# Order of the softmax work and of the value split in two attention layers of a fused kernel

**Trace summary.** One profiled execution on the slowest core, in us unless ns is written; L12 is line 12 of the kernel. 1 busy time (PEld: TensorE's weight loads), 2 busy tenths in 40 slices (PEclk: granted clock), 3 DMA queues, 4 the chain that ended last, 5 costly groups with the idle time before them and its releaser, 6 DMA issues. The chain is left out here.

```text
span 3835.5 us, 51359 instructions
## 1 busy us (share of the span) xinstructions
PE 3421.5 (89%) x16992; PEld 2625.8 (68%) x16992; DVE 2030.5 (53%) x3313; ACT 1240.1 (32%) x2647; POOL 1025.9 (27%) x793
## 2 busy tenths in 40 slices
PE   5999789999967869999999999968699999999977
PEld 4888544444436558887888888756588888888744
DVE  6444488888736544455544554454544444444453
ACT  2222255555522112333332332311223333333311
POOL 1333123333310223133232323223422221222120
PEclk8999899999988979999999999989799999999966
DMA  4333400000001011111111111000211111111001
GB/s 139 98 97 95 133 12 16 11 11 16 11 6 66 36 42 33 43 36 46 36 30 44 36 46 31 19 9 3 61 36 55 46 36 54 46 45 45 14 15 44
DMA packets 168740, 162.92 MB, mean 42 GB/s; under 512 B 10576, under 2 KB 142288, under 8 KB 162144
## 3 DMA queue, kind: packets, MB, share of 16 engines
q1 hardware_dynamic: 168672, 162.07, 13.8%
HBM read 123.24 MB, written 38.80 MB: 42 GB/s over the span
## 5 line engine op out<-in xcount | busy, mean ns | idle before, releaser
L843 DVE TENSOR_TENSOR X<-X,at_ps_wo 128x512 f32<-128x512 f32 x256 | 175.8, 687 | 813.9 <-PE at_ps_wo L731 813.9
L731 PE MATMUL at_ps_wo<-at_wo_hi,at_ot_hi 128*128 128x512 f32 x1024 | 434.0, 424 | 82.7 <-DVE at_ot_lo L831 82.7
L675 PE MATMUL at_ps_q<-at_xt_hi,at_wq_hi 128*128 128x512 f32 x1024 | 426.9, 417 | 19.0 <-POOL at_wq_lo L633 19.0
L788 ACT CAST at_ot_hi<-at_ps_pv 128x512 fp32r<-128x512 f32 x256 | 150.1, 586 | 876.6 <-PE at_ps_pv L718 876.3
L675 PE MATMUL at_ps_q<-at_xt_lo,at_wq_hi 128*128 128x512 f32 x1024 | 405.0, 396 | 0.0
L675 PE MATMUL at_ps_q<-at_xt_hi,at_wq_lo 128*128 128x512 f32 x1024 | 404.5, 395 | 0.0
L731 PE MATMUL at_ps_wo<-at_wo_hi,at_ot_lo 128*128 128x512 f32 x1024 | 404.3, 395 | 0.0
L731 PE MATMUL at_ps_wo<-at_wo_lo,at_ot_hi 128*128 128x512 f32 x1024 | 403.4, 394 | 0.0
L653 POOL TENSOR_TENSOR at_prob<-at_prob,at_rc 128x1024 f32<-128x1024 f32 x64 | 121.9, 1904 | 878.0 <-DVE at_rc L871 878.0
L695 PE MATMUL at_ps_sc<-at_k,at_q 128*128 128x64 f32 x2048 | 353.6, 278 | 1.7 <-ACT at_q L776 1.7
L695 PEld LDWEIGHTS at_ps_sc<-at_k,at_q 128*128 128x128 f32 x2048 | 306.2, 193 | 21.0 <-ACT at_q L776 2.9
(11 more groups left out here) (274 smaller groups left out, 7022.3 us busy)
## 6 DMA issues: line engine op xcount, KB each, us to landing
at_v_raw<-v_scratch SPq DMA_DIRECT2D x256, 128.0 KB, 3.0
v_scratch<-kv_vsb SPq DMA_DIRECT2D x32, 512.0 KB, 3.6
kT_scratch<-kv_kts SPq DMA_DIRECT2D x32, 512.0 KB, 4.1
at_wq_raw<-wq_dram SPq DMA_DIRECT2D x16, 1024.0 KB, 5.0
at_k<-kT_scratch SPq DMA_DIRECT2D x64, 256.0 KB, 2.7
at_wo_raw<-wo_dram SPq DMA_DIRECT2D x16, 1024.0 KB, 5.4
kv_kts<-wkv_dram SPq DMA_DIRECT2D x4, 1024.0 KB, 5.8
kv_ct<-ctxT_dram SPq DMA_DIRECT2D x16, 256.0 KB, 4.4
```

Source lines behind the costliest of these rows:

```text
L675: mm = nc.tensor.matmul(q_ps[h % 2][:, :, :], w[:, r, h, :], x[:, r, 512 * (j % SLOTS):512 * (j % SLOTS) + 512], start=r == 0 and i == 0, ...
L731: mm = nc.tensor.matmul(wo_ps[:, :], x[:, t % 2, h, :], w[:, h, :], start=h == 0 and i == 0, stop=h == GROUP - 1 and i == 2)
L788: nc.scalar.copy(by_sequence(ot_hi, t), pv_of_tile).then_inc(s["othi"], 1)
L843: nc.vector.tensor_tensor(tile, tile, wo_ps[:, :], ALU.add).then_inc(s["xacc"], 1)
```

**Timings so far.**

| what | before |
|---|---|
| median of 3 runs | 3827.22 us |
| lowest and highest | 3825.28, 3828.12 us |
| span of the profiled execution | 3835.5 us |
| TensorE busy in that span | 3421.5 us (89%) |
| VectorE, ScalarE, GpSimd busy | 2030.5, 1240.1, 1025.9 us |
| granted TensorE clock, 1500 to 2500 us (most of the rms layer) | 0.99 |
| granted TensorE clock, 2750 to 3700 us (fourth attention) | 0.98 |

**Computes.**

```python
def _L2_xattn_ref(hidden_states, cross_attention_states, attention_mask, Wq, Wk, Wv, Wo, q_norm_w, k_norm_w):
    H, KVH, HD = (32, 8, 128)
    q = (hidden_states @ Wq.T).reshape(bsz, q_len, H, HD).transpose(0, 2, 1, 3)
    k = (cross_attention_states @ Wk.T).reshape(bsz, kv_len, KVH, HD).transpose(0, 2, 1, 3)
    v = (cross_attention_states @ Wv.T).reshape(bsz, kv_len, KVH, HD).transpose(0, 2, 1, 3)
    q = _rmsnorm(q, q_norm_w)
    k = _rmsnorm(jnp.repeat(k, 4, axis=1), k_norm_w)
    v = jnp.repeat(v, 4, axis=1)
    scores = jnp.einsum('bhqd,bhkd->bhqk', q, k) * scale + attention_mask
    probs = jax.nn.softmax(scores, axis=-1)
    out = jnp.einsum('bhqk,bhkd->bhqd', probs, v)
    return out.transpose(0, 2, 1, 3).reshape(bsz, q_len, H * HD) @ Wo.T
...
    x = x + _L2_xattn_ref(_layernorm(x), ctx_4096, mask, ...)
    x = x + _L2_ffn_ref(_layernorm(x), ...)
    x = x + _L3_xattn_ref(_layernorm(x), ctx_4096, ...)   # the same with biases, no rmsnorm, no mask
    x = x + _L3_ffn_ref(_layernorm(x), ...)
```

**Modification.** On GpSimd, in both layers, the split of the values of slot m-1 moves behind the multiplication of the probabilities by the reciprocal. In the rms layer alone VectorE's softmax is cut in three: scaling and mask stay at t = 0, maximum and shift go to t = 1, sum and reciprocal from t = 1 to t = 2, each ahead of or behind the accumulation of its tile as before; and ScalarE issues the exponential behind the rounding of the queries of t = 1 instead of ahead of it. In the fourth attention those stay where they were. No operation is added or taken away.

```diff
@@ -647,10 +647,10 @@
                     if rms:
                         pool.wait_ge(s["rvar"], m)
                         nc.gpsimd.tensor_tensor(rr[:, :], rv[:, :], c.neghalf[:, :], ALU.pow).then_inc(s["rinv"], 1)
-                    split_v(m - 1, j - 1)
                     pool.wait_ge(s["rcp"], m)
                     half = prob[:, (j - 1) % 2, :, :]
                     nc.gpsimd.tensor_tensor(half, half, over_keys(rc[:, :]), ALU.mult).then_inc(s["prob"], 1)
+                    split_v(m - 1, j - 1)
                 if j == SLOTS - 1 and not isinstance(g, int):
                     c.wait_alone("pool", pool, s["wq_in"], (g + 1) * 16 + 16)
                     for h in range(GROUP):
@@ -787,6 +787,11 @@
                 act.wait_ge(s["wo"], at("wo", m * TPS + t - 1))
                 nc.scalar.copy(by_sequence(ot_hi, t), pv_of_tile).then_inc(s["othi"], 1)
 
+            def exponential(m, j):
+                act.wait_ge(s["shift"], at("shift", m))
+                half = prob[:, (j - 1) % 2, :, :]
+                nc.scalar.activation(half, half, ACT.Exp, scale=1.0 if rms else SCALE).then_inc(s["exp"], 1)
+
             def wo_rounded(g, m):
                 act.wait_ge(s["wo_in"], g * 16 + 16)
                 act.wait_ge(s["wo"], at("wo", m * TPS))
@@ -804,12 +809,12 @@
                             pt_rounded(m - 2, t + 1)
                     if soft and t == TPS - 1:
                         pt_rounded(m - 1, 0)
-                    if soft and t == 1:
-                        act.wait_ge(s["shift"], at("shift", m))
-                        half = prob[:, (j - 1) % 2, :, :]
-                        nc.scalar.activation(half, half, ACT.Exp, scale=1.0 if rms else SCALE).then_inc(s["exp"], 1)
+                    if soft and t == 1 and not rms:
+                        exponential(m, j)
                     if new:
                         q_rounded(m, g, j, t)
+                    if soft and t == 1 and rms:
+                        exponential(m, j)
 
             act.sem_inc(s["q"], LEAD["q"])
             if rms:
@@ -842,19 +847,22 @@
                 tile = c.X[:, TPS * j + t, :]
                 nc.vector.tensor_tensor(tile, tile, wo_ps[:, :], ALU.add).then_inc(s["xacc"], 1)
 
-            def softmax_shift(m, j):
-
-
+            def softmax_logits(m, j):
                 half = prob[:, j % 2, :, :]
                 dve.wait_ge(s["sc"], at("sc", m + 1))
+                dve.wait_ge(s["rinv"], m + 1)
+                nc.vector.scalar_tensor_tensor(half, sc_ps[:, :, :], SCALE, over_keys(rr[:, :]), ALU.mult, ALU.mult)\
+                  .then_inc(s["raw"], 1)
+                dve.wait_ge(s["raw"], at("raw", m + 1))
+                nc.vector.tensor_tensor(half, half, mask[:, :].unsqueeze(1).to_broadcast([P, CMB, S]), ALU.add)\
+                  .then_inc(s["masked"], 1)
+
+            def softmax_shift(m, j):
+                half = prob[:, j % 2, :, :]
                 if rms:
-                    dve.wait_ge(s["rinv"], m + 1)
-                    nc.vector.scalar_tensor_tensor(half, sc_ps[:, :, :], SCALE, over_keys(rr[:, :]), ALU.mult, ALU.mult)\
-                      .then_inc(s["raw"], 1)
-                    dve.wait_ge(s["raw"], at("raw", m + 1))
-                    nc.vector.tensor_tensor(half, half, mask[:, :].unsqueeze(1).to_broadcast([P, CMB, S]), ALU.add)\
-                      .then_inc(s["masked"], 1)
                     dve.wait_ge(s["masked"], m + 1)
+                else:
+                    dve.wait_ge(s["sc"], at("sc", m + 1))
                 source = half if rms else sc_ps[:, :, :]
                 nc.vector.reduce_max(mx[:, :], source, AX.X).then_inc(s["max"], 1)
                 dve.wait_ge(s["max"], m + 1)
@@ -883,11 +891,13 @@
                             pt_rest(m - 2, t + 1)
                     if soft and t == TPS - 1:
                         pt_rest(m - 1, 0)
-                    if soft and t == 0:
+                    if soft and rms and t == 0:
+                        softmax_logits(m - 1, j - 1)
+                    if soft and t == rms:
                         softmax_shift(m - 1, j - 1)
                     if old:
                         accumulate(m - 2, j - 2, t)
-                    if soft and t == 1:
+                    if soft and t == 1 + rms:
                         softmax_sum(m - 1, j - 1)
 
             for x in ("raw", "shift", "ptlo", "otlo", "xacc"):
```

More of the change, by code:

```diff
@@ L843, in accumulate @@
                 nc.vector.tensor_tensor(tile, tile, wo_ps[:, :], ALU.add).then_inc(s["xacc"], 1)
+            def softmax_logits(m, j):
[7 more added lines that the diff above has]
+                  .then_inc(s["masked"], 1)
             def softmax_shift(m, j):
                 half = prob[:, j % 2, :, :]
-                dve.wait_ge(s["sc"], at("sc", m + 1))
                 if rms:
-                    dve.wait_ge(s["rinv"], m + 1)
-                    nc.vector.scalar_tensor_tensor(half, sc_ps[:, :, :], SCALE, over_keys(rr[:, :]), ALU.mult, ALU.mult)\
-                      .then_inc(s["raw"], 1)
-                    dve.wait_ge(s["raw"], at("raw", m + 1))
-                    nc.vector.tensor_tensor(half, half, mask[:, :].unsqueeze(1).to_broadcast([P, CMB, S]), ALU.add)\
-                      .then_inc(s["masked"], 1)
                     dve.wait_ge(s["masked"], m + 1)
+                else:
+                    dve.wait_ge(s["sc"], at("sc", m + 1))
                 source = half if rms else sc_ps[:, :, :]
```

**Outcome.** Change in run time: +1.6%.

The changed kernel took 3890.36 us (3881.61 to 3901.80, four launches) beside 3827.67 us before; the ratio is 1.0161, with a 95% interval of 1.014 to 1.0181. It is slower, by 62.7 us where +24 us had been forecast.

A forecast was written before the change was run, and what follows sets the result against it. TensorE was taken to bound both attention layers; 66 us of waits removed and 90 us added, with no change in the other layer, gave +24 us, 3851 us. Range 3838 to 3866; slower 0.87.

The forecast's parts named there:

- The wait at t = 1 for the low half of the outputs goes, 66 us.: Rms layer, tile 1: TensorE's idle of about 2.2 us a slot disappears, 30 x 2.2 = 66 us saved.
- The sum behind tile 2's accumulation exposes 3.0 us a slot, 90 us.: Rms layer: TensorE waits for the new probabilities before their transposes, 30 x 3.0 = 90 us added.
- The later splits of values and weights cost nothing.: Value split needed only next slot; weight splits end some 2 us into it, inside VectorE's slack; other layer: no change.
- The sum of the waits is the change of the time.: Whole kernel: 66 us of waits removed and 90 us added give +24 us, 3851 us.
- The other outcome that had been weighed: Rms layer: tile 2's chain mostly hides behind queued scores and values, under 1.5 us a slot exposed, about 3805 us; faster 0.07.

**Why the direction was right and the size wrong.**

The main cause of the slowdown: the sum and the reciprocal of the softmax were put behind tile 2's accumulation in VectorE's queue. TensorE then stands idle for 2.81 us in each of 30 slots ahead of the transposes of the new probabilities (88.0 us with one more wait behind these slots), and in nearly all of them its granted clock falls to 0.50 in the idle time, which costs another 2.5 us a slot. With these two instructions ahead of the accumulation the kernel took 3743.7 us instead of 3890.4: 146.6 us less, where the wait itself was 88.0 us.

Step by step:

- "The wait at t = 1 for the low half of the outputs goes, 66 us." It held, with a size that was 9 us too large. The wait fell from 72.2 to 9.4 us in the layer, and from 57.0 us to nothing in the thirty slots: only every fourth slot had waited 2.1 to 2.2 us, nearly all others 1.8 to 1.9 us. The reason held as well: the mask addition had been held up by GpSimd's split, which ran beside it; 3.06 us in the mean before, 1.23 us after, and 1.23 us too with GpSimd's edit alone. That edit alone took the wait in the thirty slots from 57.0 to 4.8 us and the kernel from 3827.2 to 3759.5 us, so moving the maximum and the shift added little to it. In the trace before, the addition began 0.8 us behind the start of the split and ended 1.1 us behind its end, almost its whole length alone. The Trainium skill, SBUF — State Buffer, section "SBUF: two separate sides", says that a VectorE operation with two SBUF inputs and a GpSimd operation that reads SBUF exclude each other, the later one blocking wholly; the traces agree, with these numbers.
- "The sum behind tile 2's accumulation exposes 3.0 us a slot, 90 us." It held: 2.81 us a slot, 84.2 us in the thirty slots. The chain from accumulation to multiplication took 4.09 us in both traces, and how little TensorE had queued beside it could be read from the order of its instructions.
- "The later splits of values and weights cost nothing." It held: no wait for them grew in the rms layer. In the other layer TensorE's wait for the low halves is 10.5 us in both traces.
- "The sum of the waits is the change of the time." This is the step that failed: what TensorE's clock costs behind the new wait was left out of the sum. Exchanging the waits made a slot 0.7 us longer (from 34.4 us, the mean before where the clock had not fallen, to 35.1 us, the length with the wait filled by products that nobody reads), 21 us over 30 slots. That this is near the 24 forecast is in part luck, as both waits had been taken some 6 to 9 us too large. The clock made 28 of the slots 2.5 us longer again (35.1 to 37.5 us), 69 us. The first of the thirty was 4 us longer (39.05 us), in part by a low clock from the start of the layer, for with the wait filled it still took 37.16 us. Four slots in which the clock had fallen before give 6 us back: 21 + 69 + 4 - 6 = 88 us, beside 88.4 us measured over those 30 slots.

The rest of the way to the total: the first slot, which has no tile accumulation to stand behind, was 5.8 us shorter, and the program outside these slots was some 18 us shorter in this pair of profiled executions. 88 - 6 - 18 = 64 us, where the spans differ by 64.6 us. Of the 18 us, 6.6 us lie between the last of these slots and the first output projection of the fourth attention. They seem to belong to the change, for that stretch took 270.4 to 271.8 us in the three kernels with VectorE's new order and 275.4 to 277.4 us in the three with the old one. Another 12 us lie in the last feed-forward block, from the last output projection to the end (179.4 us before, 167.3 us after). No instruction of that block was changed, yet it took 167.3 to 173.7 us in those first three kernels and 179.4 to 182.9 us in the others, with a granted clock of 0.68 to 0.70 in the first and 0.65 to 0.66 in the others. With one trace of each kernel, whether this is an effect or scatter stays open.

What could have been seen ahead: in the trace before, the clock already fell in four slots, behind waits of 1.8 to 2.2 us. Here is one, in stretches of 1 us of the kernel before, with the instruction that ended the wait:

```profile
1500.75 0.50 PE L731 MATMUL at_ps_wo<-at_wo_hi,at_ot_hi 128*128 128x512 f32 x1 [1.81 <-DVE at_ot_lo L831]
```

```profile
1500.00:1501.00 1.00, 0.25 (x1) 1.00 0.50 140
1501.00:1502.00 1.00, 1.00 (x4) 0.62 0.00 0
1502.00:1503.00 1.00, 1.00 (x4) 0.50 0.00 0
1503.00:1504.00 1.00, 1.00 (x4) 0.50 0.00 0
1504.00:1505.00 1.00, 1.00 (x5) 0.68 0.00 0
1505.00:1506.00 1.00, 1.00 (x9) 1.00 0.00 0
```

A mean clock of 0.99 over the layer hid it. The forecast exchanged a wait of about 2 us for one of about 3 us and priced both by their length alone. The Trainium skill, TensorE: Matmul & The Clock Gate, section "HAM oscillation — how this bites in real kernels", describes the pattern: a loop whose every turn has an idle time of TensorE can pay for a fallen clock at every turn. The trace after agrees in 28 of the 29 slots behind the second, though with a shorter idle time: in the page's example the waits are for transfers of some 3 to 5 us, and here it was 2.81 us.

The other outcome that had been weighed, that most of the new wait would hide behind scores and values that TensorE still had queued, did not come true: 2.81 us were exposed, and not under 1.5.

**What to carry to other kernels.**

In an in-order queue, ask of every instruction that is moved which wait it now stands behind; here a sum that needed nothing from tile 2 inherited tile 2's wait, and two instructions put ahead of it turned 3890 us into 3744 us. Price a recurring idle time of TensorE in two parts, its length and what the clock costs behind it, and look for slots of the same work with unequal lengths in the trace before: here they showed that the clock was already falling now and then. And when an elementwise operation takes longer than its like (3.06 us beside 1.23 us for the same shape), look at what GpSimd does beside it, before spreading it over more tiles.

**What the runs showed of the hardware.**

- The granted clock fell in 4 of 29 slots behind idle times of 1.8 to 2.2 us, in 13 of 29 behind 2.4 to 2.75 us, and in 28 of 29 behind 2.81 us. The price of one fall was 1.5 us of slot length in the first two cases and 2.5 us in the last. It also fell behind six of six idle times of 1.6 to 2.0 us in the kernel whose long wait was filled, so the length of the idle time is not all that decides.
- Products that nobody reads, issued into the idle time, kept the clock up: slots of 35.0 to 35.2 us instead of 37.5, with the order of the other engines' work unchanged. But the longer loop body brought idle times of 1.6 to 2.0 us once in a turn of the loop that no semaphore accounts for, and with them six falls of the clock; the cause of these idle times stays open.
- The mask addition and GpSimd's subtraction, both with two inputs in SBUF, didn't run side by side: 2.68 to 3.19 us for an addition that takes 1.22 us alone.
